# State-space stage on one core: a couple's two exponentials in front of the side jobs on ScalarE, output sums moved from TensorE to VectorE

## The chip, the cores and the metric

The kernel runs on 1 core of one Trainium2 chip. The metric is the device time of one execution in microseconds (us): the median of three executions of the kernel before is 11845.85 us (11845.09 to 11861.82).

## The reference

The program is a chain of stages: a state-space block of 12 layers, a convolution block, an attention, a graph-routed mixture of experts, a second attention and a second mixture of experts. The change touches only the first. For each layer and each of 8 sequences of 1024 steps and 64 channels it computes:

```python
xn = layernorm(x); xp = xn @ pw.T + pb; z = silu(xp)
u_f = softplus(xp @ cfw.T + cfb)             # forward direction
u_b = softplus(xp[::-1] @ cbw.T + cbb)       # backward direction
def _ssm(x, dbc_w, dtp_w, dtp_b, A_log, Dp):
    A = -jnp.exp(A_log)
    dbc = jnp.einsum('bld,ed->ble', x, dbc_w)
    delta, Bm, Cm = jnp.split(dbc, [DT_RANK, DT_RANK + D_STATE], axis=-1)
    delta = softplus(delta @ dtp_w.T + dtp_b)
    # h[t] = exp(delta[t]*A) * h[t-1] + delta[t]*B[t]*x[t]   (16 states a channel)
    # y[t] = sum over the states of h[t] * C[t]
    return y + x * Dp
out = _ssm(u_f)*z + _ssm(u_b)[::-1]*z + x    # the next layer's x
```

## The kernel before

**Turns and units.** Two sequences fill the 128 partitions (64 channels each), so a layer is 4 turns and the stage is 12 x 4 = 48 turns of the same program, turns 1 to 46 as a hardware loop. A turn has 32 units k: two directions, two halves of the 1024 steps, 8 units for each (direction, half). A unit handles two of the 16 states for the two sequences: one VectorE scan over 512 steps for each of two tile halves. Two units with the same row of C are a couple c = k // 2, so a turn has 16 couples.

**What a couple needs.** TensorE's `exponents` (L286, L289) writes the arguments of both units into the two `ring` tiles of PSUM and may start only when both have been read (`e_read`). ScalarE's `decay` (L428) reads one ring tile and writes `dA`, one of four. TensorE's `inputs` (L304) makes `B_ps`, one of two, once the scan of two units back is done. VectorE's `scan` (L691) makes `h`; GpSimd (called POOL in the rows) multiplies it with the row of C into `hC` (L602), except for the units in `ASIDE = (3, 6, 15, 17, 20, 24)`, which VectorE multiplies (L699, `output_aside`). TensorE's `add_y` (L313) sums `hC` over the states into `y_ps`, three couples later, and `scale_y` (L710) on VectorE takes each of four groups of 8 units out of it. SyncE fetches the rows of C (`Cb`) from HBM.

**Side jobs.** One PSUM bank, `pp`, serves all small matmuls of a turn, one after another: TensorE writes it, ScalarE (or VectorE) reads it, then the next job may begin. Which job runs in which unit is written out by hand in `front` and `back`; most prepare the next turn (centre `xc`, variance `var`, projection `xp`, the two softplus arguments `cf` and `cb`, the rates `dt0` and `dt1`, the rows B and C `BC`, whose three bfloat16 digits `rest` and `low` peel off). Further ScalarE work stands in `between` (logarithms, L439 and L441; the scaled layer norm, L520; `scale_log`, L444; `rates`, L537) and in `early` (`scale_log` of the backward direction; SiLU between two table loads, L546 to L550).

**The order on each engine.** The queues are in order. ScalarE, for each unit k: the `front` job, `decay(k + 2)`, the `back` job, `early`, `between`. TensorE, for each unit k: the `front` job, `inputs(k + 1)`, then `add_y` if k is even or `exponents` of the couple two ahead if k is odd, then the `back` job. VectorE: `scan(k)`, an aside product for k - 3, `scale_y` at k = 4, 12, 20, 28, `gate` at k = 7 and 31. GpSimd: the product of unit k, then `early` and `ahead`.

**The tail of a turn's output.** Jobs `sk_0`, `sk_1` make `skip` = D * (u0 + u1) with a diagonal matrix `w_d` on TensorE (L335, L336), copied out by ScalarE (L469). Jobs `comb0` and `comb1` add `g_fwd`, `g_bwd` and `skip` with three identity matmuls (L320 to L322). VectorE's `gate` (L713) multiplies by z from PSUM, and GpSimd's `update` (L609) adds the result to x.

Of the kernel before, what the change touches and what calls it, by code (L numbers as in the profile page):

```python
# [2 lines left out]
P = 128  # L3
B, C, H, W = 8, 64, 32, 32
L = H * W
# [53 lines left out]
def ssm_stage(nc, x_in, params, consts, selectors, c_rows, x_sb, t_sb):  # L59
# [15 lines left out]
    ASIDE = (3, 6, 15, 17, 20, 24)  # L75

    front = {1: "rest1_0", 3: "rest1_1", 22: "rest0_0", 24: "rest0_1"}
    back = {0: "BC1_0", 1: "low1_0", 2: "BC1_1", 3: "low1_1", 4: "xc_0", 5: "xc_1", 6: "comb0",
# [3 lines left out]
    everything = [jobs[k] for k in range(UNITS) for jobs in (front, back) if k in jobs]  # L82
    own_jobs = [n for n in everything if n[:2] in ("sk", "co") or n[:-2] in ("BC1", "rest1", "low1")]
# [3 lines left out]
    def serial(body, name, last=False):  # L87

        if isinstance(body, int) and body < 0:
            return opening.index(name) + 1  # L90
        i = (own_jobs if last else everything).index(name)
        missing = isinstance(body, int) and body == 0 and i < everything.index("comb0")
        return body * FULL + len(opening) + i + (1 if missing else 0)
# [6 lines left out]
    act_a = Ahead("rstd xn w_d cf_exp cf_ln cb_exp cb_ln dt0_exp dt0_ln lr0 dt1_exp dt1_ln rates")  # L100
    act_e = Ahead("lr1 z")
# [11 lines left out]
    with ExitStack() as ctx:  # L113
# [6 lines left out]
        def some(name, shape, count=2):  # L120
# [6 lines left out]
        w_dt, w_d = sb("w_dt", [P, P]), sb("w_d", [P, P])  # L127
# [4 lines left out]
        z, gz, g_fwd, skip = (spare[:, i * L:(i + 1) * L] for i in range(4))  # L132
        g_bwd = sb("g_bwd", [P, HALF])
# [17 lines left out]
        scanned, prod_ready, aside_ready, y_taken, updated = (  # L151
            sem(n) for n in ("scanned", "prod_ready", "aside_ready", "y_taken", "updated"))
# [52 lines left out]
        with nc.Block() as block:  # L205
# [53 lines left out]
            def _(pe):  # L259
# [57 lines left out]
                def combine(t, half):  # L317

                    pe.wait_ge(y_taken, t * GROUPS + (4, 3)[half])
                    M(pp[:, :], ident, g_fwd[:, halves[half]], start=True, stop=False)  # L320
                    M(pp[:, :], ident, g_bwd[:, :], start=False, stop=False)
                    M(pp[:, :], ident, skip[:, halves[half]], start=False, stop=True).then_inc(job_made, 1)  # L322

                def own(t, name, last):

                    begin(t, name, last)
                    if name[:3] == "BC1":
                        product(par[:, W_BC:W_BC + P], u[1][:, in_half(name)])
                    elif name[:5] == "rest1":
                        take_off(0)  # L330
                    elif name[:4] == "low1":
                        take_off(1)
                    elif name[:2] == "sk":
                        pe.wait_ge(act_ahead, act_a.after("w_d", t))
                        M(pp[:, :], w_d[:, :], u[0][:, in_half(name)], start=True, stop=False)  # L335
                        M(pp[:, :], w_d[:, :], u[1][:, in_half(name)], start=False, stop=True).then_inc(job_made, 1)  # L336
                    elif name == "comb0":
                        combine(t - 1, 0)
                    elif name == "comb1":
                        combine(t, 1)  # L340
# [32 lines left out]
                def job(t, name, first, last):  # L373

                    if name is None:
                        return
                    if name in opening:
                        if not last:
                            ahead(t + 1, name)
                    elif not (first and name == "comb0"):  # L380
# [31 lines left out]
                pe.wait_ge(job_read, serial(TURNS - 1, "comb1", True))  # L412
                combine(TURNS - 1, 0)

            @block.scalar
            def _(act):
# [40 lines left out]
                def own(t, name, last):  # L457
# [55 lines left out]
                def between(t, k):  # L513
# [7 lines left out]
                    elif k == 12:  # L521
                        A(w_d[:, :], ident, ACT.Copy, scale=vec(V_D)).then_inc(act_ahead, 1)
# [13 lines left out]
                    elif k == 29:  # L536
                        A(rates[:, :], par[:, W_ALOG:W_ALOG + QUADS * P], ACT.Exp).then_inc(act_ahead, 1)  # L537

                def early(t, k, first, last):
# [5 lines left out]
                    elif k == 9:  # L545
                        nc.scalar.preload_act_table_set("silu_and_others")  # L546
                        if not first:
                            act.wait_ge(job_read, serial(t, "comb0", last))
                        A(z, xp[:, :], ACT.Silu).then_inc(act_early, 1)
                        nc.scalar.preload_act_table_set("natural_log_exp_and_others")  # L550

                def job(t, name, last):

                    if name is None or name[:4] == "comb":
# [39 lines left out]
            def _(pool):  # L594
# [16 lines left out]
                def early(t, k, first, last):  # L611
# [5 lines left out]
                    elif k == 5 and not first:  # L617
                        pool.wait_ge(job_read, serial(t, "comb0", last))
# [5 lines left out]
                def ahead(t, k):  # L624
# [6 lines left out]
                    elif k == 14:  # L631
                        pool.wait_ge(act_ahead, act_a.after("cf_ln", t))
                        if running:
                            pool.wait_ge(job_made, serial(body, "sk_1"))
                        softplus(u[0], 0)
                    elif k == 16:
                        pool.wait_ge(act_ahead, act_a.after("cb_ln", t))
                        softplus(u[1], 1)
# [35 lines left out]
                pool.wait_ge(job_read, serial(TURNS - 1, "comb1", True) + 1)  # L674
# [3 lines left out]
            def _(dve):  # L678
# [22 lines left out]
                def scale_y(t, group):  # L701
# [5 lines left out]
                    elif group == 2:  # L707
                        dve.wait_ge(pool_early, pool_e.after("dx1", t))
                    out = g_fwd[:, halves[half]] if d == 0 else g_bwd[:, :]
                    V.tensor_tensor(out, dx[d][:, halves[half]], y_ps[:, :], ALU.mult).then_inc(y_taken, 1)  # L710

                def gate(half):
                    V.tensor_tensor(gz[:, halves[half]], z[:, halves[half]], pp[:, :], ALU.mult).then_inc(job_read, 1)  # L713

                def turn(t, first, last):

                    for k in range(UNITS):
# [3 lines left out]
                        if k == 4 and not first:  # L721
                            scale_y(t - 1, 3)
                        elif k == 7 and not first:
                            dve.wait_ge(job_made, serial(t, "comb0", last))
                            gate(0)
                        elif k in (12, 20, 28):
                            scale_y(t, (k - 12) // GROUP)
                        elif k == 31:
                            dve.wait_ge(job_made, serial(t, "comb1", last))
                            dve.wait_ge(act_early, act_e.after("z", t))  # L730
                            if not first:
                                dve.wait_ge(updated, t)
                            gate(1)
# [5 lines left out]
                scale_y(TURNS - 1, 3)  # L739
                dve.wait_ge(job_made, serial(TURNS - 1, "comb1", True) + 1)  # L740
                gate(0)
# [2766 lines left out]
```

## Time and profile before

| | |
|---|---|
| median of three executions | 11845.85 us |
| the profiled execution's own time | 11793.07 us |
| its span, first to last instruction | 11791.3 us |
| the stage's stretch used for means, 640 to 7590 us | 6950 us |
| busy in that stretch: TensorE, VectorE, GpSimd, ScalarE | 4980.25, 4274.72, 4060.81, 3464.74 us |
| granted TensorE clock in that stretch, whole execution | 0.87, 0.854 of full speed |

Busy time is a mean over the stretch; engines wait for one another in between, and TensorE's clock is granted at full or at half rate, so 0.87 is a mix of the two. Everything after about 7600 us belongs to other stages, which the diff leaves as they are.

### The profile page before, as it was taken

The page shows a single profiled execution, that of the slowest core. Times are in us where ns is not written, and L with a number is a line of the kernel's source. Part 1 is how long each engine was busy: PE and PEld are TensorE (multiplying, and loading weights), DVE is VectorE, ACT ScalarE, POOL GpSimd, SP SyncE. Part 2 cuts the span into 40 slices and gives each one's busy share as a digit, 9 for nine tenths or more (in the row PEclk, how much of TensorE's full clock was granted, in tenths as well). Part 3 has the DMA queues.
Part 4 walks back from the last instruction along what each step waited for, and adds up shares of the span by engine and source line. Part 5 has one row for each costly group of instructions (what it writes and reads, how often), then busy time and mean ns, then how long its engine had stood idle before and what let it go on. Part 6 is the DMA issues. An engine that isn't in the chain of part 4 may idle for free. (4 is left out here: it accounts for less than half of the span.)

```text
span 11791.3 us, 141133 instructions
## 1 busy us (share of the span) xinstructions
PE 8602.3 (73%) x46087; PEld 3568.3 (30%) x46087; DVE 6852.8 (58%) x7530; ACT 5255.3 (45%) x7189; POOL 5988.6 (51%) x3431
## 2 busy tenths in 40 slices
PE   0167777777777777777777777797997899997469
PEld 0022222222222222222222222232333677775432
DVE  8646666666666666666666666633775555552334
ACT  0054554545455544555554445322764355442124
POOL 0045555555555555555555555534001777776027
PEclk9578888888888888888888888887997899996569
DMA  0112222222222222222222222200001222221012
GB/s 8 30 55 63 65 63 63 65 63 63 65 65 63 65 65 63 65 65 65 65 65 63 65 63 65 70 4 9 1 1 7 38 27 27 27 27 13 4 50 89
DMA packets 258964, 561.47 MB, mean 48 GB/s; under 512 B 102018, under 2 KB 125570, under 8 KB 256434
## 3 DMA queue, kind: packets, MB, share of 16 engines
q1 hardware_dynamic: 211538, 540.50, 16.4%
q0 software_dynamic: 47136, 17.04, 3.3%
q8 instruction: 189, 3.10, 0.1%
q14 instruction: 101, 0.83, 0.0%
HBM read 504.92 MB, written 50.92 MB: 47 GB/s over the span
## 5 line engine op out<-in xcount | busy, mean ns | idle before, releaser
L602 POOL TENSOR_TENSOR hC<-h,Cb 128x1024 f32<-128x1024 f32 x1248 | 3008.1, 2427 | 2688.4 <-PE y_ps L313 2678.1
L691 DVE TENSOR_TENSOR_SCAN h<-dA,B_ps 128x512 f32<-128x512 f32 x1536 | 1772.2, 1203 | 1365.9 <-PE B_ps L304 1182.4
L286 PE MATMUL ring<-delta,rates 32*128 32x512 f32 x6144 | 1109.2, 797 | 1635.5 <-ACT dA L428 1591.3
L691 DVE TENSOR_TENSOR_SCAN h<-dA,h,B_ps 128x512 f32<-128x512 f32 x1536 | 1858.2, 1261 | 495.6 <-PE B_ps L304 431.2
L428 ACT ACTIVATE dA<-ring 128x1024 f32<-128x1024 f32 x1536 | 1540.5, 1017 | 539.1 <-PE ring L289 528.3
L2773 POOL DMA_INDIRECT g_got<-scratch_node,g_idx x1152 | 1147.1, 996 | 359.9 <-issue 350.7
L2823 PE MATMUL g_pick<-g_third,g_hot 128*128 128x256 bf16 x10752 | 1263.6, 275 | 0.0
L289 PE MATMUL ring<-q,stk 32*128 32x512 f32 x6144 | 1152.3, 828 | 0.0
L2823 PEld LDWEIGHTS g_pick<-g_third,g_hot 128*128 128x128 bf16 x10752 | 1020.1, 98 | 206.3 <-issue 81.4
L286 PEld LDWEIGHTS ring<-delta,rates 32*128 32x128 f32 x6144 | 270.5, 206 | 2088.3 <-ACT dA L428 1846.3
L313 PE MATMUL y_ps<-hC,stk 128*32 128x512 f32 x6144 | 847.5, 625 | 4.1 <-POOL hC L602 4.1
L2869 ACT ACTIVATE g_hot<-g_fill 128x512 bf16<-128x512 f32 x896 | 485.8, 594 | 653.9 <-PE g_fill L2806 652.2
L2934 DVE COPY_PREDICATED g_pick<-g_bits,g_pick 128x512 f32<-128x512 int32 (+3 forms) x896 | 369.1, 412 | 540.0 <-PE g_pick L2823 516.0
L304 PE MATMUL B_ps<-Bpart,sel 96*128 96x512 bf16 x1536 | 615.8, 401 | 23.5 <-DVE h L691 23.3
L1464 ACT ACTIVATE g_both<-g_ab 128x1024 f32<-128x1024 f32 x512 | 497.1, 1023 | 215.3 <-PE g_ab L1386 214.8
L289 PEld LDWEIGHTS ring<-q,stk 32*128 32x128 f32 x6144 | 415.0, 245 | 484.9 <-issue 484.9
L2618 POOL DMA_INDIRECT scratch_place<-r_adst,start_idx x64 | 62.9, 983 | 917.1 <-DVE r_adst L2653 897.9
L699 DVE TENSOR_TENSOR hC<-h,Cb 128x1024 f32<-128x1024 f32 x288 | 514.4, 1786 | 0.0
L1386 PE MATMUL g_ab<-g_query,g_key 32*128 32x512 f32 x2048 | 498.6, 636 | 9.5 <-ACT g_both L1464 9.5
L1522 DVE TENSOR_REDUCE g_mrow<-g_top 128x1 f32<-128x1024 f32 x256 | 313.4, 1224 | 233.5 <-PE g_top L1414 224.3
L2249 PE MATMUL o_ps<-o_con,o_key 128*128 128x128 f32 x224 | 50.6, 420 | 451.5 <-DVE o_key L2302 370.2
L1414 PE MATMUL g_top<-g_plain,g_key 32*128 32x512 f32 x1024 | 313.6, 690 | 71.3 <-DVE g_mrow L1522 69.4
(514 smaller groups left out, 13042.8 us busy)
## 6 DMA issues: line engine op xcount, KB each, us to landing
Cb<-scratch_c_rows SPq DMA_DIRECT2D x3072, 128.0 KB, 2.7
eb_share<-scratch_gate_rows SPq DMA_DIRECT2D x128, 256.0 KB, 3.5
par<-in_ssm SPq DMA_DIRECT2D x48, 643.5 KB, 3.9
scratch_edge<-g_out SPq DMA_DIRECT2D x64, 384.0 KB, 2.3
g_got<-scratch_node,g_idx POOLq DMA_INDIRECT x1152, 2.6
scratch_c_rows<-rows SPq DMA_DIRECT2D x192, 64.0 KB, 2.4
scratch_place<-s_zero SPq DMA_DIRECT2D x4, 1024.0 KB, 10.7
g_tgt<-scratch_place SPq DMA_DIRECT2D x1, 4096.0 KB, 15.4
```

The costliest lines, as they stand in the source:

```text
L286: M(ring[s // 2][:, halves[s % 2]], rates[strip(s), jq * P:(jq + 1) * P], delta[d][strip(s), halves[half]], start=True, stop=False)
L289: made = M(ring[s // 2][:, halves[s % 2]], stack[strip(s), :], q[d][strip(s), halves[half]], start=False, stop=True)
L304: M(B_ps[k % 2][:, :], sel[:, 2 * jq + b, :], Bpart[d][:, halves[half]], start=True, stop=True).then_inc(b_made, 1)
L313: added = M(y_ps[strip(s), :], stack[:, 0:STRIP], hC[(2 * c + s // 2) % OUTS][:, halves[s % 2]], start=c % 4 == 0, stop=c % 4 == 3)
L428: A(dA[k % DECAYS][:, :], ring[k % 2][:, :], ACT.Exp, scale=-1.0).then_inc(e_read, 1)
L602: G.tensor_tensor(in_two(hC[k % OUTS]), in_two(hst[k % STATES]), spread(k), ALU.mult).then_inc(prod_ready, 1)
L691: V.tensor_tensor_scan(out[:, ::step], dA[k % DECAYS][:, halves[dh]][:, ::step], B_ps[k % 2][:, ::step], begin, ALU.mult, ALU.add).then_in ...
L699: V.tensor_tensor(in_two(hC[k % OUTS]), in_two(hst[k % STATES]), spread(k), ALU.mult).then_inc(aside_ready, 1)
L1386: last = M(pair_ps[h][:, halves[branch]], key[p % 3][rows, j * P:(j + 1) * P], query[p % 3][rows, halves[half]], start=True, stop=True)
L1464: A(both[g % 2][:, h, :, :].rearrange("p a t -> p (a t)"), pair_ps[h][:, :], ACT.Exp).then_inc(exped, 1)
L2773: nc.gpsimd.indirect_dma_start(out=got[g][:, j, :], out_offset=None, in_=node_tbl, in_offset=Off(ap=idx[b % 2][:, at + j:at + j + 1], axis ...
L2823: last = nc.tensor.matmul(to, ones[:, q, v, k, :], third[part][:, v * RESTS:(v + 1) * RESTS, :].rearrange("p r f -> p (r f)"), start=(v == ...
```

## The change

1. ScalarE runs `decay(k + 2)` and `decay(k + 3)` together at each even unit k, ahead of the `front` and `back` jobs; before, one stood in each unit, behind the `front` job.
2. On TensorE `inputs(k + 1)` comes ahead of the `front` job.
3. The skip term: `w_d`, its two jobs and two PSUM copies go. ScalarE writes `skip[0]` = D * u0 and `skip[1]` = D * u1 straight from SBUF (128 x 1024 each, at k = 10 and 11), with D kept in `d_kept`.
4. The sum: `comb0` and `comb1` go. VectorE adds `skip[0]` to `g_fwd` (k = 14, 22), `skip[1]` to `g_bwd` (k = 29, and 5 of the next turn), `g_fwd` to `g_bwd` (k = 30, and 6), each 128 x 512 in SBUF, and `gate` reads SBUF instead of PSUM.
5. `ASIDE` has four units, (6, 15, 20, 24): units 3 and 17 go to GpSimd.
6. `rates` is made at k = 28, before at 29. New semaphores `summed` and `gated` take over the waits on the removed jobs.

```diff
-    ASIDE = (3, 6, 15, 17, 20, 24)
+    ASIDE = (6, 15, 20, 24)
...
-    back = {0: "BC1_0", 1: "low1_0", 2: "BC1_1", 3: "low1_1", 4: "xc_0", 5: "xc_1", 6: "comb0",
-            7: "var_0", 8: "var_1", 9: "fold", 10: "sk_0", 11: "sk_1", 12: "xp_0", 13: "xp_1",
+    back = {0: "BC1_0", 1: "low1_0", 2: "BC1_1", 3: "low1_1", 4: "xc_0", 5: "xc_1", 7: "var_0", 8: "var_1", 9: "fold", 12: "xp_0", 13: "xp_1",
             14: "cf_0", 15: "cf_1", 16: "cb_0", 17: "cb_1", 19: "dt0_0", 20: "dt0_1",
-            21: "BC0_0", 22: "low0_0", 23: "BC0_1", 24: "low0_1", 25: "dt1_0", 26: "dt1_1", 30: "comb1"}
+            21: "BC0_0", 22: "low0_0", 23: "BC0_1", 24: "low0_1", 25: "dt1_0", 26: "dt1_1"}
...
@@ TensorE
-                def combine(t, half):
-
-                    pe.wait_ge(y_taken, t * GROUPS + (4, 3)[half])
-                    M(pp[:, :], ident, g_fwd[:, halves[half]], start=True, stop=False)
-                    M(pp[:, :], ident, g_bwd[:, :], start=False, stop=False)
-                    M(pp[:, :], ident, skip[:, halves[half]], start=False, stop=True).then_inc(job_made, 1)
...
-                    elif name[:2] == "sk":
-                        pe.wait_ge(act_ahead, act_a.after("w_d", t))
-                        M(pp[:, :], w_d[:, :], u[0][:, in_half(name)], start=True, stop=False)
-                        M(pp[:, :], w_d[:, :], u[1][:, in_half(name)], start=False, stop=True).then_inc(job_made, 1)
...
-                        job(t, front.get(k), first, last)
                         if not (last and k + 1 >= UNITS):
                             inputs(t, k + 1, last)
+                        job(t, front.get(k), first, last)
...
@@ ScalarE
-                    elif name[:2] == "sk":
-                        A(skip[:, in_half(name)], pp[:, :], ACT.Copy).then_inc(job_read, 1)
...
-                        A(w_d[:, :], ident, ACT.Copy, scale=vec(V_D)).then_inc(act_ahead, 1)
+                        A(d_kept[:, :], vec(V_D), ACT.Copy).then_inc(act_ahead, 1)
...
-                    elif k == 29:
+                    elif k == 28:
                         A(rates[:, :], par[:, W_ALOG:W_ALOG + QUADS * P], ACT.Exp).then_inc(act_ahead, 1)
...
+                    elif k in (10, 11):
+                        d = k - 10
+                        act.wait_ge(act_ahead, act_a.after("d_kept", t))
+                        act.wait_ge(pool_ahead, pool_a.after(f"u{d}", t))
+                        ge(act, summed, SUMS * t - 1 + d if not first else 0)
+                        A(skip[d][:, :], u[d][:, :], ACT.Copy, scale=d_kept[:, :]).then_inc(act_early, 1)
...
                     for k in range(UNITS):
+                        if k % 2 == 0 and not (last and k + 2 >= UNITS):
+                            decay(t, k + 2)
+                            decay(t, k + 3)
                         job(t, front.get(k), last)
-                        if not (last and k + 2 >= UNITS):
-                            decay(t, k + 2)
                         job(t, back.get(k), last)
...
@@ VectorE
-                def gate(half):
-                    V.tensor_tensor(gz[:, halves[half]], z[:, halves[half]], pp[:, :], ALU.mult).then_inc(job_read, 1)
+                def add_skip(t, d, half, before):
+
+                    out = g_fwd[:, halves[half]] if d == 0 else g_bwd[:, :]
+                    dve.wait_ge(y_taken, before)
+                    dve.wait_ge(act_early, act_e.after(f"skip{d}", t))
+                    V.tensor_tensor(out, out, skip[d][:, halves[half]], ALU.add).then_inc(summed, 1)
+
+                def add_forward(t, half):
+
+                    dve.wait_ge(summed, SUMS * t + (5, 3)[half])
+                    V.tensor_tensor(g_bwd[:, :], g_bwd[:, :], g_fwd[:, halves[half]], ALU.add).then_inc(summed, 1)
+
+                def gate(t, half, first):
+
+                    dve.wait_ge(summed, SUMS * t + (6, 4)[half])
+                    dve.wait_ge(act_early, act_e.after("z", t))
+                    if half == 1 and not first:
+                        dve.wait_ge(updated, t)
+                    V.tensor_tensor(gz[:, halves[half]], z[:, halves[half]], g_bwd[:, :], ALU.mult).then_inc(gated, 1)
```

## Rows read from the trace of the kernel before

**Rows 1.** Head of the profile's page.

```profile
span 11791.3 us, 141133 instructions
```

**Rows 2.** The stage: PE, PEld, DVE, ACT, POOL busy; clock, DMA share, GB/s.

```profile
640.00:7590.00 6950.00, 4980.25 (x23098) 1478.87 (x23098) 4274.72 (x3648) 3464.74 (x4375) 4060.81 (x1725) 0.87 0.23 64
```

**Rows 3.** The line of `rates`, once a turn: duration ns, first and last start.

```profile
L537 ACT ACTIVATE rates<-par x48: 613/632/634, 642.4 to 7456.7; 128x512 f32<-128x512 f32 x48
```

**Rows 4.** Waits in the stage: total us, times, longest us.

```profile
POOL hC L602 <- PE y_ps L313: 2678.1, 573, 14.3
...
PE ring L286 <- ACT dA L428: 1591.3, 618, 4.9
```

**Rows 5.** Timeline of ScalarE around one couple (k = 15 to 17).

```profile
3051.07 1.00 ACT L428 ACTIVATE dA<-ring 128x1024 f32<-128x1024 f32 x1
3051.98 0.68 ACT L433 ACTIVATE soft<-pp,par 128x512 f32<-128x512 f32 x1
3052.55 0.69 ACT L434 ACTIVATE relu<-pp,par 128x512 f32<-128x512 f32 x1
3053.12 1.03 ACT L428 ACTIVATE dA<-ring 128x1024 f32<-128x1024 f32 x1
```

**Rows 6.** Timeline of TensorE in the same place.

```profile
3048.96 1.12 PE L267 MATMUL pp<-xp,par 128*128 128x512 f32 x2
...
3054.20 1.50 PE L286 MATMUL ring<-delta,rates 32*128 32x512 f32 x8 [3.90 <-ACT dA L428]
3055.46 1.95 PE L289 MATMUL ring<-q,stk 32*128 32x512 f32 x8
3057.34 1.57 PE L267 MATMUL pp<-xp,par 128*128 128x512 f32 x2
...
3064.36 1.42 PE L286 MATMUL ring<-delta,rates 32*128 32x512 f32 x8 [3.91 <-ACT dA L428]
```

**Rows 7.** Timeline of the last couples of the stage, no side jobs.

```profile
7551.06 1.14 PE L286 MATMUL ring<-delta,rates 32*128 32x512 f32 x8
7552.03 1.04 PE L289 MATMUL ring<-q,stk 32*128 32x512 f32 x8
...
7555.24 1.14 PE L286 MATMUL ring<-delta,rates 32*128 32x512 f32 x8
```

**Rows 8.** Groups of instructions, the stage: count, busy us, mean ns, idle before.

```profile
L602 POOL TENSOR_TENSOR hC<-h,Cb 128x1024 f32<-128x1024 f32 x1248 | 3008.1, 2427 | 2688.4 <-PE y_ps L313 2678.1 <-DVE h L691 10.2
...
L428 ACT ACTIVATE dA<-ring 128x1024 f32<-128x1024 f32 x1536 | 1540.5, 1017 | 539.1 <-PE ring L289 528.3 <-DVE h L691 10.3
...
L699 DVE TENSOR_TENSOR hC<-h,Cb 128x1024 f32<-128x1024 f32 x288 | 514.4, 1786 | 0.0
...
L449 ACT ACTIVATE digit<-pp 96x512 bf16<-96x512 f32 x190 | 112.5, 592 | 2.2
...
L444 ACT ACTIVATE lr<-dx,stk 128x1024 f32<-128x1024 f32 x95 | 108.6, 1143 | 0.2 <-POOL dx L616 0.2
...
L439 ACT ACTIVATE soft<-soft 128x1024 f32<-128x1024 f32 x95 | 100.4, 1057 | 3.0
...
L713 DVE TENSOR_TENSOR t_sb<-t_sb,pp 128x512 f32<-128x512 f32 x96 | 64.7, 674 | 73.6 <-PE pp L322 73.6
...
L546 ACT ACT_TABLE_LOAD x48 | 61.6, 1283 | 0.8
...
L520 ACT ACTIVATE xc<-xc,par 128x1024 f32<-128x1024 f32 x47 | 57.8, 1231 | 0.0
```

**Rows 9.** VectorE's product of C beside GpSimd: duration min/median/max, then one place.

```profile
L699 DVE TENSOR_TENSOR hC<-h,Cb x288: 1191/2098/3123, 673.4 to 7557.1; 128x1024 f32<-128x1024 f32 x144
...
3009.59 1.89 POOL L622 TENSOR_TENSOR q<-lr 128x1024 f32<-128x1024 f32 x1 [0.82 <-ACT lr L444]
...
3010.46 2.10 DVE L699 TENSOR_TENSOR hC<-h,Cb 128x1024 f32<-128x1024 f32 x1
...
3011.44 3.33 POOL L602 TENSOR_TENSOR hC<-h,Cb 128x1024 f32<-128x1024 f32 x1
```

More of the change, by code:

```diff
@@ L90, in serial @@
             return opening.index(name) + 1
-        i = (own_jobs if last else everything).index(name)
-        missing = isinstance(body, int) and body == 0 and i < everything.index("comb0")
-        return body * FULL + len(opening) + i + (1 if missing else 0)
+        return body * FULL + len(opening) + (own_jobs if last else everything).index(name) + 1
     class Ahead(Steps):
@@ L98, in after @@
             return turn * len(self.names) + self.names.index(name) + 1
-    act_a = Ahead("rstd xn w_d cf_exp cf_ln cb_exp cb_ln dt0_exp dt0_ln lr0 dt1_exp dt1_ln rates")
-    act_e = Ahead("lr1 z")
+    act_a = Ahead("rstd xn d_kept cf_exp cf_ln cb_exp cb_ln dt0_exp dt0_ln lr0 dt1_exp dt1_ln rates")
+    act_e = Ahead("lr1 z skip0 skip1")
     pool_a = Ahead("xhat u0 u1 delta0 dx0 q0 delta1")
@@ L131, in ssm_stage @@
         spare = t_sb[:, :, :].rearrange("p a c -> p (a c)")
-        z, gz, g_fwd, skip = (spare[:, i * L:(i + 1) * L] for i in range(4))
-        g_bwd = sb("g_bwd", [P, HALF])
+        z, gz, g_fwd, skip0 = (spare[:, i * L:(i + 1) * L] for i in range(4))
+        skip, g_bwd = [skip0, sb("skip_1", [P, L])], sb("g_bwd", [P, HALF])
         u, delta, dx, q = some("u", [P, L]), some("delta", [P, L]), some("dx", [P, L]), some("q", [P, L])
@@ L379, in job @@
                             ahead(t + 1, name)
-                    elif not (first and name == "comb0"):
+                    else:
                         own(t, name, last)
@@ L547, in early @@
                         if not first:
-                            act.wait_ge(job_read, serial(t, "comb0", last))
+                            act.wait_ge(gated, 2 * t)
                         A(z, xp[:, :], ACT.Silu).then_inc(act_early, 1)
                         nc.scalar.preload_act_table_set("natural_log_exp_and_others")
+                    elif k in (10, 11):
[4 more added lines that the diff above has]
+                        A(skip[d][:, :], u[d][:, :], ACT.Copy, scale=d_kept[:, :]).then_inc(act_early, 1)
                 def job(t, name, last):
-                    if name is None or name[:4] == "comb":
+                    if name is None:
                         return
@@ L637, in ahead @@
                         pool.wait_ge(act_ahead, act_a.after("cb_ln", t))
+                        if running:
+                            pool.wait_ge(act_early, act_e.after("skip1", body))
                         softplus(u[1], 1)
@@ L720, in turn @@
                             output_aside(t, k - 3)
[L721 to L726, printed above, removed]
-                            scale_y(t, (k - 12) // GROUP)
-                        elif k == 31:
[L729 to L733, printed above, removed]
+                        if not first:
+                            last_half(t - 1, k)
+                        if k in (12, 20, 28):
+                            scale_y(t, (k - 12) // GROUP)
+                        forward_sums(t, k)
+                        if k == 29:
+                            add_skip(t, 1, 1, t * GROUPS + 3)
+                        elif k == 30:
+                            add_forward(t, 1)
+                        elif k == 31:
+                            gate(t, 1, first)
                 turn(0, True, False)
@@ L738, in _ @@
                 turn(TURNS - 1, False, True)
-                scale_y(TURNS - 1, 3)
-                dve.wait_ge(job_made, serial(TURNS - 1, "comb1", True) + 1)
-                gate(0)
+                for k in range(4, 8):
+                    last_half(TURNS - 1, k)
 Q_COLS = 64
```

36 lines of the change are left out of this document (23 added, 13 removed).

## The prediction

> **What bounds the kernel now.** I began with the head of the page and the busy time of the stage by stretch [rows 1, 2]. The diff touches only the state-space stage. The line of `rates` runs once a turn: 47 intervals from 642.4 to 7456.7 us make 145.0 us a turn [rows 3], 9.06 a couple. The 6950 us stretch is 47.9 turns, so a turn has 103.9 us of TensorE, 89.2 of VectorE, 84.7 of GpSimd and 72.3 of ScalarE [rows 2]. No engine is near 145: a loop of waits sets the pace.
>
> The waits say which. TensorE stood 1591.3 us for `dA` ahead of `exponents`, 618 times [rows 4]: 33 us a turn. GpSimd waits longer (2678.1 us), but for `y_ps`, which TensorE makes late because it stood for `dA`: an effect. The timeline shows the place. ScalarE ends the first `dA` of a couple at 3052.07, then does the even unit's job (0.68 and 0.69), and only then the second `dA`, to 3054.15 [rows 5]; TensorE, idle for 3.90 us, starts `exponents` at 3054.20 [rows 6]. So the loop of a couple is: `exponents`, TensorE's odd job, ScalarE's odd work, `dA`, ScalarE's even work (with its wait for TensorE), `dA`, the next `exponents`. All of ScalarE's work lies in it.
>
> How short can it be? In the last couples, with no side jobs, `exponents` begin at 7551.06 and 7555.24, 4.2 us apart, and take 2.0 [rows 7]. That is the loop without side work. After its wait at 3054.20 TensorE ran at half rate, 3.2 us for the same work and 1.57 for a job of 1.12 [rows 6]. The granted clock of the stage is 0.87 [rows 2], so 26% of the time is at 1.2 GHz.
>
> **The change part by part.**
>
> *Exponentials in pairs.* Both `dA` now follow the odd work at once; even work runs beside the next `exponents`. I name a couple by the odd unit k whose `exponents` open it. Its new length is 4.3 us (4.2 as above and a handoff), plus TensorE's odd job (1.0 from the 1.12 row, overlapping its successor; 0.3 taken for a bfloat16 digit job), plus ScalarE's odd work: 1.3 for a two-part argument [rows 5], 0.6 for a read, 1.2 for two (L449) [rows 8], 2.2 for exponential and logarithm (L439 and, for the logarithm, L444) [rows 8], 1.2 for the layer norm, 1.1 for `scale_log`, 3.6 for SiLU with two table loads of 1.28. At full clock:
>
> k = 1: 6.7 (read, and `rest1_1` still delays the next `exponents` by 1.5); 7: 7.0; 9: 8.7 (table loads); 11: 6.6; 13: 5.9; 15 and 17: 8.7 each (argument and logarithm, odd both times, so still in the loop); 19: 6.5; 21 and 23: 7.6 each (`low0` waits for a digit read after the pair, 1.2); 25: 7.7. These eleven make 81.7. The even logarithms (20, 26) fit beside `exponents` and the odd job but for about 0.5.
>
> *VectorE's couples.* In the other five the loop is shorter than VectorE's work. A unit of scans is (89.2 - 6 x 1.79 - 6 x 0.7) / 32 = 2.33 us, what is left of VectorE's turn without its six products and its six operations on half tiles [rows 2, 8]; two units are 4.7. New are six 128 x 512 additions, and `gate` reads SBUF. No row shows such an addition: half of the 1.19 minimum for a 128 x 1024 product is 0.6, half of the 3.12 maximum 1.6 [rows 9]; `gate` from PSUM took 0.67 [rows 8]. I take 1.4, toward the upper end, because these fall where GpSimd is busy. So k = 3: 6.7 (scans 4.7, `scale_y` 0.6, one addition); 5: 7.0 (an addition and `gate`, 7.5, of which 0.5 catches up); 27: 7.3 (product 2.0, `scale_y`); 29: 7.5 (two additions); 31: 6.1 (`gate`). Sum 34.6. VectorE's turn: 89.2 - 2 x 1.8 - 2 x 0.7 + 8 x 1.4 + 0.6 = 96.
>
> Why 1.4: VectorE's product at 3010.46 took 2.10 instead of 1.19 and got moving when GpSimd's `q` ended at 3011.48; GpSimd's product issued at 3011.44 then took 3.33 instead of about 2.35 [rows 9]. The mean was 1.79, so 0.6 of waiting each while GpSimd was busy 58% of the time [rows 2, 8]. At the 73% of below it is about 0.8, on 0.6.
>
> "SBUF — State Buffer" of the Trainium skill, section "SBUF: two separate sides", says that a VectorE operation with two SBUF inputs and a GpSimd operation take an exclusive lock for the whole instruction. By that rule the change turns two products into eight such additions and gates (twelve lock takers a turn for six), and each could wait for one whole GpSimd operation; the trace agrees in the place above, 2.10 for 1.19. What it would make of the time is the second rival.
>
> *Removed from TensorE:* two `sk` jobs (4 matmuls of 128 x 512) and two `comb` jobs (6), about 9 us a turn at 0.9 each. They lay in even units, or beside ScalarE's work in the loop; in the new couples TensorE has slack, so I count nothing more. If that slack were gone they would be worth 9.
>
> *ScalarE:* two PSUM copies and `w_d` (0.39) leave, two copies of 128 x 1024 come, 1.06 (L439 is the nearest, L520's 1.23 the other end) [rows 8]. Turn about 73. `skip[1]` is odd (in k = 11's 6.6 above, 1.06 + 1.23); `skip[0]` hides.
>
> *GpSimd:* two more products, 2 x 2.43 [rows 8]: 89.6, plus what it loses to the lock, up to 12 x 0.6 = 7. Not a bound at 120; it lags behind in units 27 to 3 and has about two couples of room. If that is gone `add_y` is late.
>
> *Front job behind `inputs`, `rates` at 28, semaphores:* `inputs` no longer waits for a digit read of about 1.2; that wait hid behind `dA`. Taken as nothing; plus or minus 1 a turn.
>
> *Clock.* Sum at full rate 81.7 + 34.6 = 116.3. In the old turn 26% of 145 is 38 us at half rate; TensorE was busy 72% of the time, so about 13 us of stretch. In the new turn it has about 82 us of full-rate work in 116, again 70%. A couple gives it 2.0 for `exponents`, 1.0 to 2.0 of jobs, 1.1 for `add_y` and 0.7 for two `inputs`, 5 to 6 in all, so waits of about 3 us or more stay at k = 9, 15, 17, 27, 29. I take a stretch of 11, of which 8 lie on the path (VectorE covers k = 27 and 29). Ends: 0 and 13.
>
> **Sum.** 116.3 + 8 = 124.3 us a turn, 20.7 less than 145.0. Times 48 turns: 993 us. Profiled execution 11793 (span 11791.3 and 2 around it [rows 1]) - 993 = 10800. The median of the three runs is 52.8 above the profiled one, 0.45%; with it 10850.
>
> **The rivals.**
>
> 1. *TensorE stays at full rate.* Its waits become shorter than 3.9 us in most couples. For: in the last couples, where TensorE hardly waits, it works at full rate [rows 7]. Against: five couples keep long waits. 116.3 a turn: 28.7 x 48 = 1378, 10470. Chance 0.12.
> 2. *VectorE and GpSimd's lock paces the turn.* Each of twelve VectorE operations waits a whole 2.35 instead of 0.8, 1.55 x 12 = 19 more, of which perhaps 13 on the path: 137 a turn, 8 x 48 = 384, about 11460. For: 3.12 was seen [rows 9]. Against: VectorE still has 28 us of idle time a turn. Chance 0.12.
> 3. *Slower: the pair waits for the scan.* `decay(k + 3)` at even k needs the scan of k - 1 to free its `dA` tile; before, the last scan needed was k - 2's. If VectorE is a whole scan (2.4) late in each couple, all ScalarE work behind the pair is too: 124.3 + 16 x 2.4 = 163 a turn, 18 x 48 = 850 more, 12700. It decides from 1.3 us a couple on (20.7 / 16). Against: ScalarE waited for a scan only 10.3 us in the whole stage (L428) [rows 8], and VectorE is a third idle. Chance 0.04.
> 4. *It does not shorten the loop.* The odd work stands ahead of both `dA` now; where it was the whole loop already (3057.34 to 3064.36) nothing changes. If all couples were so, 11846. Against: the waits for even work in rows 5. Chance 0.01.
>
> **Numbers.** The forecast, a loop shortened by the even work with some half-rate stretch, has 0.71. 10850 is its time. The range 10430 to 11300 takes in rival 1 and stretches to 134 a turn, half way into rival 2; about 0.2 is left out: most of rival 2, 3, 4, and a tail under 10430. Faster by over 0.2% 0.95, within 0.2% (what a measurement of this kernel can tell from no change) 0.01, slower 0.04.
>
> **What would show it.** Period of `rates` near 124; the wait of TensorE for `dA` from 33 us a turn to about 20, at k = 9, 15, 17; L428 in pairs of 1.94; VectorE's additions at 1.1 to 1.7; busy VectorE 96, GpSimd 90; clock 0.85 to 0.92. It is wrong if ScalarE waits for scans by tens of us a turn, if the additions take over 2, or if the couples at 15 and 17 are not the longest.

## The result and the profile after

The changed kernel took 10714.65 us (median of 4 executions, 10705.93 to 10716.53) against 11851.84 us before: ratio 0.9038, 95% interval 0.9023 to 0.9054. 10850 had been forecast, range 10430 to 11300. The head of the page, the stage by stretch and the line of `rates` of the changed kernel, which answer to [rows 1 to 3]:

```profile
span 10714.7 us, 139326 instructions
```

```profile
640.00:6470.00 5830.00, 4457.61 (x21979) 1300.71 (x21983) 4515.66 (x3802) 3473.48 (x4364) 4433.16 (x1805) 0.85 0.27 76
```

```profile
L516 ACT ACTIVATE rates<-par x48: 613/628/629, 642.6 to 6396.8; 128x512 f32<-128x512 f32 x48
```

A turn takes (6396.8 - 642.6) / 47 = 122.4 us, before 145.0; 124.3 had been forecast. 22.56 x 48 = 1083 us, and the profiled execution is 1077 shorter (11793.07 to 10716.53): the gain is all in this stage. (The medians differ by more, 1137 us, because the profiled execution of the kernel before lies some 55 us under its median.) A turn now has 94.8 us of VectorE (96 forecast), 93.1 of GpSimd (89.6 plus up to 7), 72.9 of ScalarE, 93.6 of TensorE. The granted clock went from 0.87 down to 0.85.

The waits of the stage, largest first among those the argument used, answer to [rows 4]:

```profile
POOL hC L588 <- PE y_ps L311: 1225.6, 428, 6.7
...
PEld B_ps L302 <- DVE h L679: 551.5, 297, 4.6
...
PE ring L284 <- ACT dA L409: 630.4, 287, 4.3
...
PE B_ps L302 <- DVE h L679: 319.3, 244, 3.7
...
ACT dA L409 <- DVE h L679: 73.4, 45, 1.7
```

TensorE's wait for `dA` fell from 1591.3 to 630.4 us, from 33 to 13.2 a turn. A wait that was hardly there has grown: TensorE for a scan, 319.3 us, since `inputs` may not write `B_ps` until VectorE has read it. In the kernel before it was:

```profile
PE B_ps L304 <- DVE h L691: 23.3, 20, 2.9
```

ScalarE's timeline at the place of [rows 5] (k = 15 to 17):

```profile
3273.38 1.15 ACT L422 ACTIVATE sq<-sq,con 128x1024 f32<-128x1024 f32 x1
3274.43 1.92 ACT L409 ACTIVATE dA<-ring 128x1024 f32<-128x1024 f32 x2
3276.24 0.69 ACT L414 ACTIVATE soft<-pp,par 128x512 f32<-128x512 f32 x1
```

Both `dA` run as one stretch of 1.92 us and the even job stands behind it. The starts of `exponents` in one turn of that timeline of TensorE give each couple's length (k is the odd unit that opens it):

```
k          9    11    13    15    17    19    21    23    25    27    29    31     1     3     5     7   sum
forecast   8.7  6.6   5.9   8.7   8.7   6.5   7.6   7.6   7.7   7.3   7.5   6.1   6.7   6.7   7.0   7.0  116.3
measured   8.4  6.6   5.7   8.5  10.2   8.0   8.0   9.8   7.4   5.8   5.6  11.1   8.0   4.9   6.7   8.4  123.1
```

The forecast row is at full rate; 8 us of half-rate stretch were to be added for the turn. The couple of 11.1 us stands out. Its timeline, all compute engines:

```profile
3325.42 2.34 POOL L591 TENSOR_TENSOR delta<-relu,soft 128x1024 f32<-128x1024 f32 x1
...
3326.11 2.19 DVE L707 TENSOR_TENSOR g_bwd<-g_bwd,skip 128x512 f32<-128x512 f32 x1
...
3327.71 7.88 POOL L588 TENSOR_TENSOR hC<-h,Cb 128x1024 f32<-128x1024 f32 x3
3328.23 2.44 DVE L679 TENSOR_TENSOR_SCAN h<-dA,h,B_ps 128x512 f32<-128x512 f32 x2
...
3330.59 2.79 DVE L712 TENSOR_TENSOR g_bwd<-g_bwd,t_sb 128x512 f32<-128x512 f32 x1
...
3331.05 1.14 PE L284 MATMUL ring<-delta,rates 32*128 32x512 f32 x8
...
3333.31 2.44 DVE L679 TENSOR_TENSOR_SCAN h<-dA,h,B_ps 128x512 f32<-128x512 f32 x2
3335.67 0.66 DVE L720 TENSOR_TENSOR t_sb<-t_sb,g_bwd 128x512 f32<-128x512 f32 x1
3335.80 0.61 PE L302 MATMUL B_ps<-Bpart,sel 96*128 96x512 bf16 x1 [2.76 <-DVE h L679]
3335.84 1.02 ACT L409 ACTIVATE dA<-ring 128x1024 f32<-128x1024 f32 x1 [1.66 <-DVE h L679]
3336.25 6.91 DVE L679 TENSOR_TENSOR_SCAN h<-dA,B_ps 128x512 f32<-128x512 f32 x6
3336.34 1.94 PE L311 MATMUL y_ps<-hC,stk 128*32 128x512 f32 x8
3338.21 2.08 PE L265 MATMUL pp<-u,par 128*128 128x512 f32 x2
```

VectorE issued an addition at 3326.11 and finished it at 3328.30, 0.54 us after GpSimd's `delta` ended at 3327.76 (such an addition takes 0.68 where GpSimd is idle). The wait stands inside the row's 2.19 us: the profile shows it as work and not as idle time. The next, issued at 3330.59, took 2.79 us beside GpSimd's products. So VectorE's scans ended late, at 3335.75. TensorE waited 2.76 us for that end and ScalarE 1.66, and TensorE came out of the wait at half rate: `add_y` took 1.94 instead of 1.07, the job 2.08 instead of 1.12. VectorE's groups, which answer to [rows 8, 9]:

```profile
L687 DVE TENSOR_TENSOR hC<-h,Cb 128x1024 f32<-128x1024 f32 x190 | 383.9, 2021 | 6.5 <-PE y_ps L311 0.2
L707 DVE TENSOR_TENSOR g_bwd<-g_bwd,skip 128x512 f32<-128x512 f32 x94 | 216.5, 2303 | 0.0
L712 DVE TENSOR_TENSOR g_bwd<-g_bwd,t_sb 128x512 f32<-128x512 f32 x94 | 162.3, 1727 | 0.0
...
L707 DVE TENSOR_TENSOR t_sb<-t_sb 128x512 f32<-128x512 f32 x95 | 65.0, 684 | 0.0
...
L720 DVE TENSOR_TENSOR t_sb<-t_sb,g_bwd 128x512 f32<-128x512 f32 x94 | 62.0, 660 | 0.0
```

The same addition costs 0.68 us at k = 14 and 22, where GpSimd is idle, and 2.30 at k = 5 and 29, where it is not. The 1.73 of L712 is a mean of two places: 2.79 at k = 30 and 0.66 at k = 6.

### The profile page after: what moved, and what is told of

It reads as the page before. It is cut to its first block and busy times, and to the rows that moved or that the text cites. A ratio compares the mean times of both kernels' runs of the same rounds, so it can differ in the third digit from the quotient of the medians.

```text
span 10714.7 us, 139326 instructions
## 1 busy us (share of the span) xinstructions
PE 8093.6 (76%) x45127; PEld 3392.9 (32%) x45127; DVE 7139.9 (67%) x7722; ACT 5275.5 (49%) x7189; POOL 6395.9 (60%) x3527
## 5 line engine op out<-in xcount | busy, mean ns | idle before, releaser
L588 POOL TENSOR_TENSOR hC<-h,Cb 128x1024 f32<-128x1024 f32 x1344 | 3368.4, 2522 | 1250.3 <-PE y_ps L311 1238.5
L409 ACT ACTIVATE dA<-ring 128x1024 f32<-128x1024 f32 x1536 | 1487.4, 1019 | 437.7 <-PE ring L287 361.9
L287 PE MATMUL ring<-q,stk 32*128 32x512 f32 x6144 | 1065.9, 771 | 0.0
L302 PEld LDWEIGHTS B_ps<-Bpart,sel 96*128 96x128 bf16 x1536 | 163.6, 107 | 1036.1 <-DVE h L679 570.3
L269 PE MATMUL pp<-digit,minus 96*96 96x512 bf16 x384 | 183.2, 477 | 303.5 <-ACT digit L430 217.5
L687 DVE TENSOR_TENSOR hC<-h,Cb 128x1024 f32<-128x1024 f32 x192 | 388.1, 2021 | 6.5 <-PE y_ps L311 0.2
```

The costliest lines, as they stand in the source:

```text
L287: made = M(ring[s // 2][:, halves[s % 2]], stack[strip(s), :], q[d][strip(s), halves[half]], start=False, stop=True)
L302: M(B_ps[k % 2][:, :], sel[:, 2 * jq + b, :], Bpart[d][:, halves[half]], start=True, stop=True).then_inc(b_made, 1)
L409: A(dA[k % DECAYS][:, :], ring[k % 2][:, :], ACT.Exp, scale=-1.0).then_inc(e_read, 1)
L588: G.tensor_tensor(in_two(hC[k % OUTS]), in_two(hst[k % STATES]), spread(k), ALU.mult).then_inc(prod_ready, 1)
```

## The experiments

The kernel before, the changed one and ten others. Turn means the period of `rates` in the profiled execution; the times are medians of four executions (ten for x2). Each ratio is to executions of the kernel before that were taken with it, with medians from 11819 to 11852 us.

```
kernel                          us       ratio to before [95%]      turn us
changed kernel              10714.65   0.9038 [0.9023, 0.9054]      122.4
x1 pairs only               10474.4    0.8859 [0.8845, 0.8874]      116.9
x2 all but pairs            11855.2    1.0023 [1.0013, 1.0033]      146.6
x3 sums on TensorE          10460.22   0.8846 [0.8831, 0.8861]      117.1
x4 one-column sums          10253.22   0.8671 [0.8657, 0.8686]      112.7
x5 skips early              10404.27   0.8810 [0.8795, 0.8824]      116.0
x6 even side work           10245.74   0.8672 [0.8658, 0.8687]      112.5
x7 TensorE sums, even        9900.12   0.8382 [0.8368, 0.8396]      105.2
x8 one skip sum              9963.8    0.8432 [0.8417, 0.8446]      106.5
x9 VectorE sums early, even 10237.38   0.8661 [0.8648, 0.8673]      112.5
x10 pairs and even only      9969.36   0.8432 [0.8416, 0.8447]      106.2
```

**x1: the pairs alone.** On the kernel before:

```diff
                     for k in range(UNITS):
+                        if k % 2 == 0 and not (last and k + 2 >= UNITS):
+                            decay(t, k + 2)
+                            decay(t, k + 3)
                         job(t, front.get(k), last)
-                        if not (last and k + 2 >= UNITS):
-                            decay(t, k + 2)
```

> The kernel before with one edit: the two exponentials of a couple first on ScalarE. Theory (the loop of waits through both exponentials sets the turn): this edit alone gives most of the 1137 us. TensorE keeps 9 us of skip and comb jobs a turn, of which sk_1 lies in the loop, and VectorE is spared the additions: 124 to 127 us a turn against 122.4 after the whole change, about 10850 us (10750 to 11000), L286's wait for dA down from 33 us a turn to under 20. Rival (the moved sums and the freed TensorE carry half of it or more): 11300 us or slower.

10474.4 us. The one edit gives more than the whole change: the pairs are the gain, and the rest costs about 240 us. The size of the expectation missed, by 376 us, and the time lies outside its range.

**x2: all but the pairs.** The same diff, reversed, on the changed kernel.

> The changed kernel with the two exponentials put back, one in each unit behind the front job. Theory: the old loop is back, about 141 to 145 us a turn, 11660 us (11500 to 11870); what is left of a gain comes from the skip jobs, for which ScalarE no longer waits. Rival (the sums on VectorE and inputs ahead of the front job matter as much): 11250 us or faster.

11855.2 us, 0.2% above before. The period of 146.6 us and the wait for `dA` tell why: it is the old loop:

```profile
PE ring L284 <- ACT dA L409: 1799.7, 709, 5.2
```

That the gain of the removed skip jobs and the cost of the additions cancel is read from the couples, not tested: against the kernel before, the one at k = 11 is 1.8 us shorter in the mean and the one at k = 31 is 5.1 longer.

**x3: the sums stay on TensorE.** x1 plus `inputs` ahead of the `front` job, `ASIDE = (6, 15, 20, 24)` and `rates` at 28.

> The kernel before with pairs, inputs ahead of the front job, four aside units and rates at 28: all of the change but the skip term and the sums, which stay on TensorE. Theory: the sums on VectorE cost about what they free. The couple at k = 31 (11.1 us in the changed kernel) falls to 8 as no addition waits for GpSimd, and TensorE's 9 us of jobs come back, sk_1 in the loop: 121 to 124 us a turn, 10700 us (10600 to 10850). Rival (freeing TensorE was worth its 9 us): 11100 us.

10460.22 us, level with x1, so these three edits together move nothing here. Against the changed kernel, what differs is the skip term and the sums: on VectorE they cost 254 us net, 5.3 us a turn. That is a difference of losses and gains. With the sums on TensorE the couple at k = 31 falls from 11.1 to 6.0 us (8 expected), and those at 1, 7 and 23 get shorter by 1.5 to 1.7 each; but the one at k = 11, where `sk_1` and its copy stand in the loop again, rises from 6.6 to 9.2, those at 29 and 5 by 0.9 and 0.6. So the removed jobs were worth something, only less than what replaced them cost. The stage's clock is 0.94, in the changed kernel 0.85.

**x4: additions of one column.** The kernel leaves out most of the sum; it serves for its time alone.

```diff
-                    V.tensor_tensor(out, out, skip[d][:, halves[half]], ALU.add).then_inc(summed, 1)
+                    V.tensor_tensor(out[:, 0:1], out[:, 0:1], skip[d][:, half * HALF:half * HALF + 1], ALU.add).then_inc(summed, 1)
...
-                    V.tensor_tensor(g_bwd[:, :], g_bwd[:, :], g_fwd[:, halves[half]], ALU.add).then_inc(summed, 1)
+                    V.tensor_tensor(g_bwd[:, 0:1], g_bwd[:, 0:1], g_fwd[:, half * HALF:half * HALF + 1], ALU.add).then_inc(summed, 1)
```

> The changed kernel with its six additions a turn cut to one column of 512, so most of the sum is left out; waits and semaphores stay. Theory (an addition of two SBUF tiles waits for a whole GpSimd operation, whatever its size): those at k = 5, 29, 30, now 2.2 to 2.8 us, stay near 1.6 to 2.2 and only lose their 0.6 of work: 1 to 2 us a turn, 10640 us (10600 to 10690). Rival (the additions are slow in themselves beside GpSimd, in proportion to their size): they fall under 0.3 us, 5 us a turn, 10470 us.

Its groups of VectorE, the same form as above:

```profile
L707 DVE TENSOR_TENSOR g_bwd<-g_bwd,skip 128x1 f32<-128x1 f32 x96 | 166.9, 1739 | 0.0
L720 DVE TENSOR_TENSOR t_sb<-t_sb,g_bwd 128x512 f32<-128x512 f32 x96 | 115.9, 1208 | 0.0
...
L712 DVE TENSOR_TENSOR g_bwd<-g_bwd,t_sb 128x1 f32<-128x1 f32 x96 | 50.9, 530 | 0.0
L707 DVE TENSOR_TENSOR t_sb<-t_sb 128x1 f32<-128x1 f32 x96 | 14.5, 151 | 0.0
```

An addition of one column took 1.74 us at k = 5 and 29 and 0.15 where GpSimd is idle. One place, k = 29:

```profile
3008.02 2.35 POOL L591 TENSOR_TENSOR delta<-relu,soft 128x1024 f32<-128x1024 f32 x1
3008.04 1.14 PE L284 MATMUL ring<-delta,rates 32*128 32x512 f32 x8 [1.79 <-ACT rates L516]
3008.72 1.67 DVE L707 TENSOR_TENSOR g_bwd<-g_bwd,skip 128x1 f32<-128x1 f32 x1
```

GpSimd's operation ends at 3010.37 and the addition at 3010.39. It is the same in every turn: at k = 5 and 29 the addition of one column ends 0.01 us (median) after an operation of GpSimd, the one of 512 columns in the changed kernel 0.55 after. So the theory's mechanism is shown: the cost is a wait for GpSimd's operation, not the elements. Its price was far off: 10253.22 us, 9.7 us a turn and not 1 to 2. The additions lost 0.5 us each, at k = 30, where the wait is mostly gone, nearly 2, and some of the waiting moved on to `gate` (0.66 to 1.21) and the products (2.02 to 2.54). The lengths of the couples divide the gain. Some 4 us of it lie at k = 29, 31 and 5, where TensorE had stood for late scans (31 alone: 11.1 to 7.8). Most of the rest, 5 us, lies at k = 1, 7 and 23 (8.0, 8.4 and 9.8 to 6.9, 6.7 and 7.6), where TensorE waits for no scan in either kernel: there it is the clock. `exponents` took 2.09, 1.44 and 2.09 us there in the changed kernel and take 1.14 (medians) now, and the stage's clock rose from 0.85 to 0.94.

The run also bears on TensorE's freed 9 us: with the additions cut down, the kernel without those jobs is 4.4 us a turn faster than x3, which has them, at the same clock of 0.94.

**x5: both skip terms early.** In the changed kernel `skip[1]` is added to `g_fwd`, not `g_bwd`:

```diff
                     if k in (14, 22):
-                        half = (k - 14) // GROUP
-                        add_skip(t, 0, half, t * GROUPS + half + 1)
+                        add_skip(t, 0, (k - 14) // GROUP)
+                    elif k in (15, 24):
+                        add_skip(t, 1, k // 24)
...
-                    elif k == 5:
-                        add_skip(t, 1, 0, t * GROUPS + 4)
...
-                        if k == 29:
-                            add_skip(t, 1, 1, t * GROUPS + 3)
-                        elif k == 30:
+                        if k == 30:
                             add_forward(t, 1)
```

> The changed kernel with both skip terms added to g_fwd in the calm units 14, 15, 22 and 24, so that no addition of skip stands at k = 5 and 29; the same six additions in all. Theory (place, not number: an addition costs where GpSimd is busy and VectorE is late): the four early ones take 0.7 us as at k = 14 and 22 now, the couple at k = 31 falls from 11.1 to 8 or 9, and TensorE's half-rate stretches behind it go: 3 to 8 us a turn, 10480 us (10330 to 10590). Rival (number: six additions cost what they cost wherever they stand): 10700 us.

10404.27 us, 6.4 us a turn less: place, not number. About 4 us of it are the couples at 31 (11.1 to 8.7), 29 and 5; 3 more are those at 7 and 23, again through the clock, and others give a little back. But the moved additions did not become cheap:

```profile
L710 DVE TENSOR_TENSOR t_sb<-t_sb,skip 128x512 f32<-128x512 f32 x94 | 230.3, 2450 | 0.0
L716 DVE TENSOR_TENSOR g_bwd<-g_bwd,t_sb 128x512 f32<-128x512 f32 x92 | 215.3, 2341 | 0.0
L724 DVE TENSOR_TENSOR t_sb<-t_sb,g_bwd 128x512 f32<-128x512 f32 x92 | 159.2, 1730 | 0.0
...
L710 DVE TENSOR_TENSOR t_sb<-t_sb 128x512 f32<-128x512 f32 x94 | 62.7, 667 | 0.0
```

Those at k = 15 and 24 take 2.45 us each where 0.7 was expected, more than at k = 5 and 29. VectorE has room there: the couples at 15, 17 and 19 keep their 8.5, 10.2 and 8.0 us. `gate` costs 1.73 for 0.66, `add_forward` 2.34 for 1.73. VectorE's operations with two SBUF inputs sum to more in the turn than in the changed kernel (the four groups here and the products: 1046 us in 47.1 turns, 22.2 us; there 890 in 47.6, 18.7) while the turn is shorter.

**x6: long side work in even units.**

```diff
-                    elif k == 15:
+                    elif k == 16:
                         logarithm(t, "cf", 0)
-                    elif k == 17:
+                    elif k == 18:
                         logarithm(t, "cb", 1)
...
-                    elif k == 9:
+                    elif k == 10:
                         nc.scalar.preload_act_table_set("silu_and_others")
...
-                    elif k in (10, 11):
-                        d = k - 10
+                    elif k in (12, 14):
+                        d = (k - 12) // 2
```

and `d_kept` from k = 12 to 17, between the two logarithms.

> The changed kernel with ScalarE's long side work moved from odd to even units: the logarithms of cf and cb from k = 15 and 17 to 16 and 18, SiLU with its two table loads from 9 to 10, the two skip copies from 10 and 11 to 12 and 14. Theory (odd work stands in a couple's loop, even work runs beside exponents): couples 9, 15 and 17 lose 3.6, 2.2 and 2.2 us less an overhang of 0.5 to 1 each, couple 11 loses 1.1: about 8 us a turn, 10330 us (10200 to 10450). Rival (ScalarE's order no longer matters once the pairs are in front; the scans and GpSimd set the pace): within 50 us of 10715.

10245.74 us, 9.9 us a turn less (8 expected). Couples 9, 15 and 17 went from 8.4, 8.5 and 10.2 to 4.9, 6.2 and 6.4; couples 11 and 13 rose from 6.6 and 5.7 to 7.4 and 6.7. ScalarE's order still sets the pace. The additions at k = 14 and 22 now take 1.83 us instead of 0.68: with the couples shorter, GpSimd is no longer idle there.

**x7: x3 with even side work.** The logarithms at 16 and 18 and SiLU at 10.

> The kernel of x3_sums_on_tensore (10460 us, 117.1 us a turn) with the logarithms at 16 and 18 and SiLU at 10. Theory as in x6: 7 us a turn less, 10120 us (10000 to 10250). Rival: 10460 us.

9900.12 us, the fastest of all, 7.6% under the changed kernel; 11.9 us a turn for 7 expected. The stage by stretch and a run of `exponents`:

```profile
640.00:5690.00 5050.00, 4278.99 (x23067) 1317.00 (x23068) 4190.30 (x3549) 3418.43 (x4377) 4309.87 (x1815) 0.98 0.31 88
```

```profile
3023.11 1.14 PE L286 MATMUL ring<-delta,rates 32*128 32x512 f32 x8 [0.48 <-ACT dA L428]
3024.07 1.04 PE L289 MATMUL ring<-q,stk 32*128 32x512 f32 x8
3029.37 1.14 PE L286 MATMUL ring<-delta,rates 32*128 32x512 f32 x8 [1.68 <-ACT dA L428]
```

The couple at k = 15 lasts 6.3 us, and the wait behind it is 1.68 us where [rows 6] had 3.90. The clock of the stage is 0.98 (0.94 in x3, 0.85 in the changed kernel), and most of the gain beyond the 7 us is that: in x3 the couple at k = 17 lasts 8.5 us in the turns in which TensorE stays at full rate and 10.2 in the others. A short wait is no promise of the full rate, though. In x7 itself, after a wait of 1.52 us:

```profile
3059.39 1.84 PE L286 MATMUL ring<-delta,rates 32*128 32x512 f32 x8 [1.52 <-ACT dA L428]
```

And the same wait of 1.79 us for `rates` stands in the changed kernel ahead of 2.09 us for these matmuls, and in x4 ahead of 1.14 (its row at 3008.04 above):

```profile
3325.44 2.09 PE L284 MATMUL ring<-delta,rates 32*128 32x512 f32 x8 [1.79 <-ACT rates L516]
```

**x8: one skip sum.** x7, the skip term made by ScalarE as in the changed kernel (at k = 12 and 14), and

```diff
+                        elif k == 17:
+                            dve.wait_ge(act_early, act_e.after("skip1", t))
+                            V.tensor_tensor(skip[:, :], skip[:, :], skip1[:, :], ALU.add).then_inc(summed, 1)
```

> As x7, and the skip term made by ScalarE from SBUF at k = 12 and 14 and summed by one VectorE addition of 128 x 1024 in the calm unit 17; the final sums stay on TensorE (three identity matmuls). TensorE loses its two skip jobs, of which sk_1 stands in the loop at k = 11 (9.3 us there). Theory: 2 to 3 us a turn under x7, 10000 us (9880 to 10120). Rival (the VectorE addition costs what the TensorE jobs did): equal to x7.

9963.8 us, 64 above x7: the two skip jobs are better left on TensorE. The 2 us that the theory counted on are there, the couples at k = 9 and 11 fell from 5.8 and 8.0 to 4.6 and 7.3. Those at 13, 19 and 23 rose by more (5.7 to 6.9, 6.5 to 7.2, 7.7 to 8.3): at k = 13 `exponents` now take 2.08 us for 1.14, and the stage's clock fell from 0.98 to 0.95.

**x9: x5 and x6 together.**

> The changed kernel with both repairs: skip terms added to g_fwd in calm units (x5, 6.6 us a turn less) and ScalarE's long side work in even units (x6, 10 us less). Theory: they touch different couples (31, 1 and 5 against 9, 15 and 17) and add: 122.4 - 16.6 = 106 us a turn, 9930 us (9850 to 10030), level with x7. Rival (they share the half-rate stretches, so part is counted twice): 10100 us.

10237.38 us, level with x6: neither what the theory said nor the rival. The four VectorE groups with two SBUF inputs, beside the products:

```profile
L716 DVE TENSOR_TENSOR g_bwd<-g_bwd,t_sb 128x512 f32<-128x512 f32 x92 | 215.0, 2337 | 0.0
L710 DVE TENSOR_TENSOR t_sb<-t_sb,skip 128x512 f32<-128x512 f32 x93 | 181.8, 1954 | 92.6 <-ACT skip L535 92.6
L724 DVE TENSOR_TENSOR t_sb<-t_sb,g_bwd 128x512 f32<-128x512 f32 x92 | 158.9, 1727 | 0.0
L710 DVE TENSOR_TENSOR t_sb<-t_sb 128x512 f32<-128x512 f32 x93 | 110.6, 1189 | 0.0
```

The addition of `skip[1]` at k = 15 comes right behind ScalarE's copy at 14 and waits for it (92.6 us, 2 us a turn). The prices of the additions do not explain the rest: `gate` at 1.73 and `add_forward` at 2.34 were so in x5 already, and those at 14 and 22 are cheaper than in x6 (1.19 for 1.83). The couples say where the gain of x5 went. Against x6 it is there at 29, 31, 5 and 7, 4.9 us in all, and is lost again at 9 (4.9 to 6.7), 13, 1 and 19. At k = 9 TensorE waits 2.67 us for a scan, as it did in x5; there SiLU made the couple long anyway and hid it, and x6's edit takes that cover away. This is read from the traces; no run took it apart.

**x10: pairs and even side work, nothing else of the change.**

> The kernel before with the pairs, the logarithms at 16 and 18 and SiLU at 10, and nothing else. Theory: inputs ahead of the front job, four aside units and rates at 28 are worth nothing, as x1 against x3 showed: 9900 us, the same as x7 within 40 us. Rival (they matter once the couples are shorter): 10000 us or slower.

9969.36 us, 69 above x7: between the theory (within 40) and the rival. Its profiled period, 106.2 us a turn, is 1.0 above x7's: the three small edits are worth about 0.7% here. They gave the same in x3 against x1, where it did not show in the total: in both pairs of runs the couples at k = 31, 1 and 3 are shorter by 0.2, 0.2 and 0.3 to 0.4 us with them, and in x3 those at 11, 23 and 25 are together longer by as much.

## Why the prediction was right or wrong

**The bound** was named rightly: a loop through both exponentials, and not a busy engine. x1 shows it by that edit alone and x2 by leaving it out.

**The sum** was 124.3 us a turn and 122.4 was measured. It holds in larger pieces, not couple by couple, and that is in part luck: at k = 27, 29 and 3 it was 5.2 us too high and at k = 31 5.0 too low. The six couples from k = 27 to 5 had 41.3 in the forecast and took 42.1. The ten others had 75.0 and took 81.0, where most of the half-rate stretch lies: 1.5 at k = 17 and 19 each, 2.2 at 23, 1.4 at 7.

**The failed step: the couple at k = 31.** It was put at 6.1 and took 11.1, and those at 27, 29 and 3 at 7.3, 7.5 and 6.7, and took 5.8, 5.6 and 4.9. I had charged VectorE's additions to the couple in which they stand. In these rows VectorE lags by a unit or two at no price; the lag of the couples from 27 on is paid mostly in one place, where `inputs` needs the late scan (2.76 us in the timeline above). The additions were put at 1.4 us each; they took 2.30 (`skip` on `g_bwd`), 1.73 (`add_forward`) and 0.68 (at k = 14 and 22), `gate` 0.66: the mean is about right and the spread is not. Two of the three signs of being wrong that the prediction had named came true. Two of the additions took over 2 us in the mean, and the couples at 15 and 17 are not the longest: those are 31, 17 and 23, with 15 fourth.

**The cost of the moved sums.** The turn's sum contained them, but the forecast never asked what the turn would be without them. x3 and x1 answer: 117, and 5.3 us a turn or 254 us are lost to them. TensorE's 9 us, counted as nothing beyond the shorter couple at k = 11, were not nothing: x4 is 4.4 us a turn under x3, though ScalarE's changed copies are part of that, and 2.6 of the loss of x3 stand at k = 11, which the prediction had right at 6.6.

**The clock.** 8 us of stretch on the path and a clock of 0.85 to 0.92 were forecast, for waits at k = 9, 15, 17, 27 and 29. The size fits (0.85; in x4 the couples at 1, 7, 17, 21 and 23 last 7.9 us less in the turns in which they are shortest). The places fit in part. A wait inside one couple stands ahead of the `exponents` that open the next, so slow ones were to be expected at k = 11, 17, 19, 29 and 31. They came at 11, 17, 19 and 29, not at 31, and at 23, 1 and 7 besides; those at 1 and 7 follow couples with waits for a scan (2.7 us at 31, 2.15 at 5), which the prediction did not have. Rival 1, full rate throughout, did not come with this change; x7 shows it at 0.98. "TensorE: Matmul & The Clock Gate" of the Trainium skill, section "What's actually happening", says that the clock's default is the throttled state and activity releases it. The rows agree in the main, with a wait of 3.90 us ahead of half rate before and one of 1.68 ahead of full rate in x7; the rows after 1.52 and 1.79 us under x7 show that the last wait alone does not decide.

**Rival 2**, the lock, does not pace the turn as a whole. It costs at k = 31, and the half-rate stretches at 1, 7 and 23 go when it is eased (x4); together these are more than the 254 us net. "SBUF — State Buffer" of the Trainium skill, section "SBUF: two separate sides", has the lock held for the whole instruction; x4 bears it out, with 1.74 us for one column and an end 0.01 us after GpSimd's. **Rival 3**, the pair waiting for a scan, exists: ScalarE's waits for a scan rose from 10.3 to 73.4 us in the stage, 45 waits of up to 1.7 us, one in nearly every turn, at k = 31; it would have needed 1.3 in every couple.

**The edits costed at nothing** (front job, `rates`, six aside units to four) were nothing in the total here: x1 and x3 differ by 14 us. Between x10 and x7 they are worth 1.0 us a turn, which is within the 1 that was allowed. The skip copies took 1.15 us for 1.06.

**The rest of the gap.** 10850 is 135 us above the median. 83 are the turn (993 forecast, 1077 in the profiled executions). The other 52 or so had been added because the median before stood that much above its profiled execution; after, the two agree (10714.65 and 10716.53), so it should not have been carried over.

## What to carry to other kernels

Where in-order engines pace one another, write out the loop from one start of the contended operation to the next and ask of each piece of side work whether it stands inside: the pairs alone were worth 28 us a turn (x1), and moving another 8 us of side work to the other side of the pair 12 more (x7). Charge an operation that VectorE shares with GpSimd by where VectorE is late, not by its own length, and price each part of a change against its absence: here one part was the whole gain and another gave 2% back. Where TensorE's waits were shortened it also lost less time at half rate (stage clock 0.87 before, 0.98 in x7), so a shortened wait can pay twice. And look for the clock in every comparison of a few us a turn: in x4 and x5 nearly half of the difference came through it, at couples in which nobody waited for what was edited, and in x8 it took back the whole gain.

## What the runs showed of the hardware that was not expected

VectorE's additions of one column, 128 x 1, took 1.74 us in the mean beside a busy GpSimd and 0.15 beside an idle one. And the turn of the changed kernel settles, half-rate stretches included: of the 47 turns between two `rates`, the first three last 113.0, 115.7 and 118.9 us, and all from the fifth on 122.87 or 122.88. In x5, from the sixth turn on, five lengths follow one another over and over, 113.2, 118.2, 113.6, 121.6 and 113.7 us, at clocks of 0.94, 0.88, 0.92, 0.86 and 0.91, for the same program each time. In the kernel before, turns last 141.8 to 146.7 us. A fixed pattern of slow stretches can thus stay with a kernel for its whole run.
